# A six-layer attention kernel: value evacuation behind the GELU, key evacuation on VectorE, another schedule for the weight loads

## The chip, the cores and the metric

One Trainium2 chip, 8 cores, the same program on each. Every core takes one of the 8 sequences (256 tokens of width 128) and all the weights; nothing is exchanged between cores. The metric is the device time of the slowest core. Engines: TensorE (PE; PEld are its weight loads), VectorE (DVE), ScalarE (ACT), GpSimd (POOL), and SyncE (SP), which here issues nearly all DMAs.

## The reference, cut to what matters

An input block (a state-space mixer, `L0_attn`) is followed by six layers (`L0_ffn`) of local attention and a gated feed-forward part. The change lies in the six layers:

```python
def attn_layer(x, Wqkv, qs, ksc, Wo):          # 16 heads of 64, windows of 32
    q, k, v = jnp.split(x @ Wqkv, 3, -1)        # x is shift_tokens(x)
    q = l2norm(q) * qs
    k = l2norm(k) * ksc
    q = q * cos * scale + rotate_half(q) * sin * scale
    k = k * cos * inv + rotate_half(k) * sin * inv
    out = local_attention(q, k, v)              # softmax over own and previous window
    return out.transpose(0, 2, 1, 3).reshape(b, n, INNER) @ Wo

def ffn_layer(x, g, bln, W1, b1, W2, b2):
    xn = (x - mu) / jnp.sqrt(var + 1e-05) * g + bln
    a, gate = jnp.split(xn @ W1 + b1, 2, -1)
    return a * jax.nn.gelu(gate, approximate=False) @ W2 + b2

for i in range(6):
    x = attn_layer(shift_tokens(x), ...) + x
    x = ffn_layer(shift_tokens(x), ...) + x
```

## The kernel before

Two tiles of 128 tokens in each of 6 layers make 12 **units**, numbered n = 2 * layer + tile. The program of each engine is written out by hand as a loop over **bodies**: body n holds the projections of unit n, the attention of unit n-1 and the feed-forward part of unit n-2 (`live(...)` leaves out what does not exist in the first and last bodies). So there are 14 bodies, 0 to 13. In a body TensorE runs, in this order: values half 0 and score half 0 of unit n-1; gates and linear part of the FFN of n-2 (L1070); transposes of the query chunk 2 and the key chunk 3 of n-1 (L963); FFN output of n-2 (L1099); score half 1 (L996); transposed probabilities; projections of q and k of unit n (L928 to L930, in layer 0 L925) between the two attends (L1023) of n-1; output projection (L1045); values half 1 of n; normalisation of n-1.

What comes out of PSUM has to be evacuated. ScalarE copies the values into `v_odd` (`evac_v`, L1202), the transposed queries and keys into `qT` and `kT` (`evac_qk`, L1213), probabilities and outputs into `pT` and `oT`, and computes squares, GELU (`gelu`, L1265) and exponentials (`exps`, L1219). It loads one function table before the GELU and another after it (L187). VectorE finds the largest score (`largest_score`, L1356), subtracts it (`subtract`, L1364), adds the FFN's bias columns in even units (`full_bias`, L1396; the GELU and the product wait for them), forms the gated product (`hidden`, L1420), which FFN output waits for, the residuals (L1385, L1453), and the rotary products (`rotate`, L1342). GpSimd adds and scales the rotary halves and splits weights.

`v_even` is a copy of `v_odd` moved by 32 rows. SyncE makes it with four DMAs per unit (`even_values`, L750 and L753) once both halves of `v_odd` are written; the first attend of the unit waits for all four. Between them, on the same in-order queue, SyncE issues the weight pieces of later layers into two-deep buffers: `raw_piece` (q and k, 4 pieces of 256 KB a layer, L162), `v_piece` (2 of 256 KB, L167), `o_piece` (2 of 256 KB, L172), `w1_piece` (2 of 170.5 KB, L178), `w2_piece` (192 KB, L182). Each piece has a wait on the work that frees its buffer, and in front of it a wait that only sets its time: for instance `sync.wait_ge(proj_mm[1], n + 1)` holds the next piece until projection 1 of unit n is done. PSUM banks are taken in turn by tables (`turns`), and the wait for a bank's last reader is made by TensorE.

Of the kernel before, what the change touches and what calls it, by code (L numbers as in the profile page):

```python
# [26 lines left out]
P = 128  # L27
# [12 lines left out]
DEPTH, HEADS, DH, WIN = 6, 16, 64, 32  # L40
# [579 lines left out]
def build_layers(nc, ctx, sb, sem, psum, bank, ident, zeros_b, xt, out, ones_mean, eps_col, xs, wts, loaded, w_qk, w_v, w_o, w_1, w_2,  # L620
# [37 lines left out]
    proj_bank, tr_bank, a_bank, f_bank = bank[0:2], bank[4:6], bank[6], bank[7]  # L658
# [13 lines left out]
    proj_mm = sems("proj_mm", 4)  # L672
# [7 lines left out]
    qk_tr = sems("qk_tr", 4)  # L680
# [31 lines left out]
    def live(n):  # L712

        return 0 <= n < UNITS
# [24 lines left out]
    def layers_sync(sync):  # L739
        def even_values(n):  # L740

            t = n % 2
            sync.wait_ge(v_evac[0], n + 1)
            sync.wait_ge(v_evac[1], n + 1)
            if n >= 2:

                sync.wait_ge(pv_mm[1], n - 1)
            for half in range(2):
                r = slice(64 * half, 64 * half + 32)
                sync.dma_start(v_even[r, 2 * t:2 * t + 2, :, :], v_odd[r, 2 * t:2 * t + 2, :, :]).then_inc(ve_dma[t], 16)  # L750
                r = slice(64 * half + 32, 64 * half + 64)
                lo = max(2 * t, 1)
                sync.dma_start(v_even[r, lo:2 * t + 2, :, :], v_odd[r, lo - 1:2 * t + 1, :, :]).then_inc(ve_dma[t], 16)  # L753

        def raw_piece(layer, k):
            if layer < DEPTH:
                if layer == 2:
                    sync.wait_ge(proj_mm[k], 2)  # L760
                else:
                    sync.wait_ge(split_done[k], layer - 2)
                load_raw(sync, wts, loaded, w_qk, layer, k)

        def v_piece(layer, half):
            if layer < DEPTH:
                if layer >= 2:
                    sync.wait_ge(v_mm[1], 2 * (layer - 1))
                load_v(sync, wts, loaded, w_v, layer, half)

        def o_piece(layer, half):
            if layer < DEPTH:
                if layer >= 2:
                    sync.wait_ge(f_mm, N_F * (2 * layer - 3) + F_OUT)
                load_o(sync, wts, loaded, w_o, layer, half)

        def w1_piece(layer, half):
            if layer < DEPTH:
                if layer >= 2:
                    sync.wait_ge(f_mm, N_F * (2 * layer - 3) + F_LINEAR)  # L780
                load_w1(sync, wts, loaded, w_1, layer, half)

        def w2_piece(layer):
            if layer < DEPTH:
                if layer >= 2:
                    sync.wait_ge(f_mm, N_F * (2 * layer - 3) + F_DONE)
                load_w2(sync, wts, loaded, w_2, layer)

        sync.wait_ge(zeroed, ZEROED)
        for layer in range(DEPTH):  # L790
            n = 2 * layer
            if layer:
                sync.wait_ge(proj_mm[1], n + 1)
                raw_piece(layer + 2, 0)
                sync.wait_ge(proj_mm[3], n + 1)
                raw_piece(layer + 2, 1)
            sync.wait_ge(qk_tr[0], n + 1)
            v_piece(layer + 1, 0)
            sync.wait_ge(sc_mm[0], n + 1)
            even_values(n)  # L800
            v_piece(layer + 1, 1)
            sync.wait_ge(sc_mm[1], n + 1)
            o_piece(layer + 1, 0)
            n = 2 * layer + 1
            sync.wait_ge(proj_mm[1], n + 1)
            o_piece(layer + 1, 1)
            if layer == 0:
                raw_piece(2, 0)
                raw_piece(2, 1)
            sync.wait_ge(proj_mm[3], n + 1)  # L810
            raw_piece(layer + 2, 2)
            sync.wait_ge(qk_tr[0], n + 1)
            raw_piece(layer + 2, 3)
            sync.wait_ge(sc_mm[0], n + 1)
            even_values(n)
            w1_piece(layer + 1, 0)
            sync.wait_ge(sc_mm[1], n + 1)
            w1_piece(layer + 1, 1)
            w2_piece(layer + 1)
        for t in range(TILES):  # L820
            sync.wait_ge(y_out, t + 1)
            sync.dma_start(out[0, t * P:(t + 1) * P, :], res[:, t, :]).then_inc(stored, 16)
        sync.wait_ge(stored, 16 * TILES)
# [326 lines left out]
    def layers_scalar(act):  # L1150
# [106 lines left out]
        def gelu_table(n):  # L1257
            load_table(nc, act, GELU_SET)

        def gelu(n):  # L1260
            act.wait_ge(f_mm, N_F * n + F_GATES)
            act.wait_ge(bias_done[0], n // 2 + 1)
            for c in range(HC):
                rows = P if c < HC - 1 else HLAST
                ins = nc.scalar.activation(gl[0:rows, c, :], f_bank[0:rows, c * (P + 1):c * (P + 1) + P], ACT.Gelu,  # L1265
                                           bias=b1[0:rows, n // 2 % 2, HC + c:HC + c + 1])
            ins.then_inc(f_act, 1)
# [4 lines left out]
        for n in BODIES:  # L1272
            if live(n - 2):
                norm_root(n - 2)
            if live(n - 1):
                inverse_norms(n - 1, 1)
            if live(n - 2):
                gelu_table(n - 2)
            if live(n - 1):
                evac_v(n - 1, 0)  # L1280
            if live(n - 2):
                gelu(n - 2)
            if live(n - 1):
                evac_qk(n - 1, 2)
                evac_qk(n - 1, 3)
            if live(n - 2):
                exp_table(n - 2)
            if live(n - 1):
                exps(n - 1, 0)
            if live(n):  # L1290
                stage_high(n)
                split_high(n, 0)
            if live(n - 1):
                evac_p(n - 1, 0)
            if live(n):
                squares(n, 0)
                second_tile_copied(n)
            if live(n - 1):
                exps(n - 1, 1)
            if live(n):  # L1300
                squares(n, 1)
                split_high(n, 1)
            if live(n - 1):
                evac_p(n - 1, 1)
                evac_o(n - 1, 0)
            if live(n):
                squares(n, 3)
            if live(n - 1):
                evac_o(n - 1, 1)
            if live(n):  # L1310
                inverse_norms(n, 0)
                squares(n, 2)
                evac_v(n, 1)
            if live(n - 2):
                last_root(n - 2)
            if live(n - 1):
                norm_square(n - 1)
            if live(n):
                evac_qk(n, 1)
                evac_qk(n, 0)  # L1320

    def layers_vector(dve):
# [22 lines left out]
        def head_sums(n, k):  # L1345
            dve.wait_ge(squared[k], n + 1)
            if n:
                dve.wait_ge(rn_steps[k // 2], 2 * n)
            nc.vector.tensor_reduce(ss[:, 8 * k:8 * k + 8], sqr[:, k, :].rearrange("p (h d) -> p h d", d=DH), AX.X,  # L1349
                                    ALU.add).then_inc(summed[k], 1)  # L1350


        def largest_score(n, g):
# [104 lines left out]
        for n in BODIES:  # L1458
            if live(n - 2):
                norm_apply(n - 2)  # L1460
            if live(n - 1):
                largest_score(n - 1, 0)
            if live(n - 2):
                full_bias(n - 2, 0)
                full_bias(n - 2, 1)
                hidden(n - 2)
            if live(n - 1):
                subtract(n - 1, 0)
            if live(n - 2):
                residual2(n - 2)  # L1470
            if live(n):
                stage_low(n)
            if live(n - 1):
                largest_score(n - 1, 1)
                subtract(n - 1, 1)
            if live(n):
                rotate(n, 0)
            if live(n - 1):
                reciprocal(n - 1, 0)
                normalise(n - 1, 0)  # L1480
            if live(n):
                rotate(n, 1)
            if live(n - 1):
                reciprocal(n - 1, 1)
                normalise(n - 1, 1)
            if live(n):
                head_sums(n, 1)
                head_sums(n, 0)
                rotate(n, 3)
                head_sums(n, 3)  # L1490
            if live(n - 2):
                last_norm(n - 2)
            if live(n - 1):
                residual1(n - 1)
            if live(n - 2):
                last_sum(n - 2)
            if live(n):
                rotate(n, 2)
                head_sums(n, 2)
# [75 lines left out]
```

## Time and profile before

| | |
|---|---|
| median of 3 runs | 273.63 us (273.55 to 275.72) |
| the profiled execution | 273.78 us |
| its span on the slowest core (core 6) | 272.0 us |
| spans of all cores | 268.8 to 272.0 us |
| busy PE, DVE, ACT, POOL | 92%, 71%, 72%, 55% |
| transfers | 23.87 MB, mean 88 GB/s |

The time of the execution is 1.8 us longer than the span of the slowest core. The rest of the text compares spans and engine times within this one execution. Times in the timeline are microseconds from the start of the span of the core in question.

### The profile page before, as it was taken

What the parts mean: (1) busy time and instruction counts of PE and PEld (TensorE: products, weight loads), DVE (VectorE), ACT (ScalarE), POOL (GpSimd) and SP (SyncE); (2) the same over time, 40 slices, a digit from 0 to 9 for tenths busy, and PEclk for the clock granted to TensorE, in tenths of its full rate; (3) what the DMA queues carried; (4) which work ended last, traced back from release to release, by engine and by line L of the source; (5) the groups of instructions that cost most, each with busy time, mean ns of one, the idle gap of its engine ahead of it and who ended that gap; (6) DMA issues with size and microseconds to landing.
All of it is one profiled execution on the core that took longest, in us unless ns stands there. A gap on an engine that the chain in (4) does not pass through costs nothing.

```text
span 272.0 us, 10591 instructions; the slowest of 8 cores (268.8 to 272.0 us)
## 1 busy us (share of the span) xinstructions
PE 249.8 (92%) x4337; PEld 179.1 (66%) x4337; DVE 191.8 (71%) x386; ACT 194.8 (72%) x404; POOL 149.1 (55%) x171
## 2 busy tenths in 40 slices
PE   8998799989989988988989999899899899999784
PEld 3864245766767675666667668676776676777563
DVE  2798755948949777757769589588596795894423
ACT  3693547597696795795796895977967849759354
POOL 6500695673765754853845937758559267165000
PEclk9999999999999999999999999999999999999899
DMA  6997017446135164153164161430420601102000
GB/s 132 189 263 199 2 40 167 128 100 141 41 100 157 33 138 116 39 127 90 41 142 100 50 166 44 109 96 24 121 78 2 161 3 22 43 2 61 22 12 10
DMA packets 13999, 23.87 MB, mean 88 GB/s; under 512 B 2176, under 2 KB 6144, under 8 KB 13952
## 3 DMA queue, kind: packets, MB, share of 16 engines
q1 hardware_dynamic: 13808, 23.13, 34.7%
q8 instruction: 35, 0.57, 0.9%
q14 instruction: 12, 0.10, 0.1%
q10 hardware_dynamic: 144, 0.07, 0.1%
HBM read 17.47 MB, written 0.13 MB: 65 GB/s over the span
## 4 chain that ended last, share of the span: by engine, by line
PE 63%; ACT 12%; issue 7%; SPq 6%; DMA 4%; DVE 3%; POOL 3%; DVEq 0%; ACTq 0%; POOLq 0%
PE psum L963 15%; PE psum L1045 8%; PE psum L1023 8%; PE psum L952 6%; PE psum L928 4%; DMA wraw<-in_w_qk 4%; PE psum L996 4%; ACT L187 4%; PE psum L930 3%; PE psum L929 3%; PE psum L1070 3%; SPq L162 2%; PE psum L1099 2%; PE psum L1054 2%; ACT gl L1265 2%
## 5 line engine op out<-in xcount | busy, mean ns | idle before, releaser
L838 POOL TENSOR_TENSOR qk<-qk 128x512 f32<-128x512 f32 x48 | 61.4, 1281 | 34.3 <-DVE qk L1342 34.3
L1342 DVE TENSOR_TENSOR qk<-psum,tab 128x1024 f32<-128x1024 f32 x48 | 58.4, 1219 | 4.7 <-ACT sqr L1173 4.4
L861 POOL TENSOR_TENSOR qk<-qk,rn 128x512 f32<-128x512 f32 x48 | 49.1, 1044 | 9.0 <-ACT rn L1188 6.9
L831 POOL TENSOR_TENSOR wl<-wraw,wh 128x512 fp32r<-128x512 f32 x20 | 25.6, 1282 | 41.1 <-ACT wh L1158 41.1
L187 ACT ACT_TABLE_LOAD x29 | 37.2, 1283 | 1.7 <-PEq L1567 1.2
L1234 ACT COPY oT<-psum 128x512 f32<-128x512 f32 x24 | 14.1, 588 | 25.2 <-PE psum L963 24.6
L1349 DVE TENSOR_REDUCE ss<-sqr 128x8 f32<-128x512 f32 x48 | 31.4, 675 | 0.0
L1173 ACT ACTIVATE sqr<-psum 128x512 f32<-128x512 f32 x48 | 28.4, 593 | 3.8 <-PE psum L930 2.3
L1356 DVE TENSOR_REDUCE mx<-psum 128x8 f32<-128x512 f32 x24 | 16.6, 692 | 15.1 <-PE psum L996 14.8
L963 PE MATMUL psum<-first,qk 128*128 128x128 f32 x192 | 26.2, 276 | 0.6 <-POOL qk L861 0.6
L952 PE MATMUL psum<-wv,xs 128*64 128x512 f32 x96 | 26.0, 617 | 0.1
L1023 PEld LDWEIGHTS psum<-v_even,pT 64*32 64x32 f32 x768 | 16.6, 107 | 14.3 <-issue 8.8
L1023 PE MATMUL psum<-v_even,pT 64*32 64x65 f32 x768 | 20.7, 227 | 4.4 <-issue 2.4
L1202 ACT COPY v_odd<-psum 128x512 f32<-128x512 f32 x24 | 14.1, 587 | 14.4 <-PE psum L952 14.3
L1045 PE MATMUL psum<-oT,wo 128*128 128x128 f32 x192 | 24.2, 279 | 0.0
L1045 PEld LDWEIGHTS psum<-oT,wo 128*128 128x128 f32 x192 | 23.2, 193 | 0.1
L963 PEld LDWEIGHTS psum<-first,qk 128*128 128x128 f32 x192 | 21.5, 141 | 2.4 <-POOL qk L861 1.2
L1023 PE MATMUL psum<-v_odd,pT 64*32 64x65 f32 x768 | 21.5, 229 | 0.8 <-issue 0.8
L996 PE MATMUL psum<-kT,qT 64*32 64x64 f32 x1536 | 20.6, 224 | 0.5 <-ACT kT L1213 0.5
L996 PEld LDWEIGHTS psum<-kT,qT 64*32 64x32 f32 x1536 | 16.7, 105 | 5.6 <-issue 5.6
L1070 PE MATMUL psum<-fx,w 128*128 128x129 f32 (+1 forms) x144 | 19.1, 282 | 0.4 <-DVE fx L1408 0.4
L1420 DVE SCALAR_TENSOR_TENSOR hd<-psum,b,gl 128x128 f32<-128x128 f32 (+1 forms) x36 | 10.4, 344 | 11.6 <-ACT gl L1265 11.6
(167 smaller groups left out, 496.3 us busy)
## 6 DMA issues: line engine op xcount, KB each, us to landing
wraw<-in_w_qk SPq DMA_DIRECT2D x24, 256.0 KB, 4.3
v_even<-v_odd SPq DMA_DIRECT2D x36, 130.0 KB, 2.4
wv<-in_w_v SPq DMA_DIRECT2D x12, 256.0 KB, 3.3
wo<-in_w_o SPq DMA_DIRECT2D x12, 256.0 KB, 3.7
w<-in_w SPq DMA_DIRECT2D x12, 170.5 KB, 3.1
w<-in_w SPq DMA_DIRECT2D x6, 192.0 KB, 3.7
v_even<-v_odd SPq DMA_DIRECT2D x12, 65.0 KB, 2.0
pr<-in_rope SPq DMA_DIRECT2D x1, 256.0 KB, 6.6
```

What stands on the lines that cost most here:

```text
L187: act.add_instruction(mybir.InstLoadActFuncSet(name=nc.get_next_instruction_name(), act_func_set_id=table_set, ins=[], outs=[]))
L838: nc.gpsimd.tensor_tensor(c, c, s[:, :, ::-1, :], ALU.add).then_inc(rope_added[k], 1)
L861: nc.gpsimd.tensor_tensor(h, h, w, ALU.mult).then_inc(qk_done[k], 1)
L952: mm = nc.tensor.matmul(proj_bank[b][64 * half:64 * half + 64, :], xs[:, 2 * layer, t * P + 64 * s:t * P + 64 * s + 64], wv[:, layer % 2, ...
L963: mm = nc.tensor.transpose(tr_bank[b][:, m * P:(m + 1) * P], blocks(m), ident[:, :])
L996: mm = nc.tensor.matmul(score_bank[b][32 * j:32 * j + 32, 256 * g + 64 * m:256 * g + 64 * m + 64], qT[rows, t, 4 * g + m, WIN * j:WIN * j ...
L1023: mm = nc.tensor.matmul(score_bank[b][32 * j:32 * j + 32, m * VW:(m + 1) * VW], pT[rows, t, 4 * g + m, WIN * j:WIN * j + WIN], v[rows, 2 * ...
L1045: mm = nc.tensor.matmul(f_bank[:, 0:P], wo[:, layer % 2, k, :], oT[:, k, :], start=(k == 0), stop=(k == PAIRS - 1), skip_group_check=True)
L1070: mm = nc.tensor.matmul(dst[0:rows, c * (P + 1):c * (P + 1) + width], w1[:, layer % 2, first_col + c * P:first_col + c * P + rows], fx[:, ...
L1173: nc.scalar.activation(sqr[:, k, :], proj_bank[PJ["qk", n, k][0]], ACT.Square).then_inc(squared[k], 1)
L1342: nc.vector.tensor_tensor(qk[:, k, :, :].rearrange("p w (h d) -> p w h d", d=DH), src, table, ALU.mult).then_inc(roped[k], 1)
L1349: nc.vector.tensor_reduce(ss[:, 8 * k:8 * k + 8], sqr[:, k, :].rearrange("p (h d) -> p h d", d=DH), AX.X, ALU.add).then_inc(summed[k], 1)
```

## The change

Three things are changed.

1. On ScalarE the GELU comes ahead of `evac_v(n - 1, 0)`, which stood ahead of it.
2. `evac_qk(n - 1, 3)`, the last key chunk, leaves ScalarE; VectorE makes it with a `tensor_copy` right behind `hidden`. On VectorE `subtract(n - 1, 0)` moves from behind `hidden` to right behind `full_bias(n - 2, 0)`.
3. On SyncE the weight pieces have other waits and another order. The first layer has a list of its own. In the later ones, q/k pieces 0, 1 and 2 of the layer after next are issued in the even body: piece 0 behind the second attend, 1 and 2 behind the output projection, and piece 3 in the odd body behind its output projection. Output weights come behind the second attend and the output projection of the odd body; the W1 pieces at its end, ahead of `even_values`; W2 and the second value piece behind `even_values`.

```diff
@@ layers_sync
         sync.wait_ge(zeroed, ZEROED)
-        for layer in range(DEPTH):
+
+        sync.wait_ge(proj_mm[3], 1)
+        v_piece(1, 0)
+        v_piece(1, 1)
+        sync.wait_ge(qk_tr[0], 1)
+        o_piece(1, 0)
+        o_piece(1, 1)
+        even_values(0)
+        sync.wait_ge(qk_tr[3], 1)
+        w1_piece(1, 0)
+        w1_piece(1, 1)
+        w2_piece(1)
+        sync.wait_ge(f_mm, F_OUT)
+        raw_piece(2, 0)
+        raw_piece(2, 1)
+        sync.wait_ge(qk_tr[0], 2)
+        raw_piece(2, 2)
+        raw_piece(2, 3)
+        even_values(1)
+        for layer in range(1, DEPTH):
             n = 2 * layer
-            if layer:
-                sync.wait_ge(proj_mm[1], n + 1)
-                raw_piece(layer + 2, 0)
-                sync.wait_ge(proj_mm[3], n + 1)
-                raw_piece(layer + 2, 1)
+            sync.wait_ge(pv_mm[1], n)
+            raw_piece(layer + 2, 0)
+            sync.wait_ge(f_mm, N_F * (n - 1) + F_OUT)
+            raw_piece(layer + 2, 1)
+            raw_piece(layer + 2, 2)
             sync.wait_ge(qk_tr[0], n + 1)
             v_piece(layer + 1, 0)
-            sync.wait_ge(sc_mm[0], n + 1)
             even_values(n)
+            sync.wait_ge(qk_tr[3], n + 1)
             v_piece(layer + 1, 1)
-            sync.wait_ge(sc_mm[1], n + 1)
+            n = 2 * layer + 1
+            sync.wait_ge(pv_mm[1], n)
             o_piece(layer + 1, 0)
-            n = 2 * layer + 1
-            sync.wait_ge(proj_mm[1], n + 1)
+            sync.wait_ge(f_mm, N_F * (n - 1) + F_OUT)
             o_piece(layer + 1, 1)
-            if layer == 0:
-                raw_piece(2, 0)
-                raw_piece(2, 1)
-            sync.wait_ge(proj_mm[3], n + 1)
-            raw_piece(layer + 2, 2)
+            raw_piece(layer + 2, 3)
             sync.wait_ge(qk_tr[0], n + 1)
-            raw_piece(layer + 2, 3)
-            sync.wait_ge(sc_mm[0], n + 1)
+            w1_piece(layer + 1, 0)
+            w1_piece(layer + 1, 1)
             even_values(n)
-            w1_piece(layer + 1, 0)
-            sync.wait_ge(sc_mm[1], n + 1)
-            w1_piece(layer + 1, 1)
+            sync.wait_ge(qk_tr[3], n + 1)
             w2_piece(layer + 1)
@@ layers_scalar
             if live(n - 2):
                 gelu_table(n - 2)
+                gelu(n - 2)
             if live(n - 1):
                 evac_v(n - 1, 0)
-            if live(n - 2):
-                gelu(n - 2)
-            if live(n - 1):
                 evac_qk(n - 1, 2)
-                evac_qk(n - 1, 3)
             if live(n - 2):
                 exp_table(n - 2)
@@ layers_vector
+        def evac_qk(n, k):
+            g, t, par = k // 2, n % 2, n // 2 % 2
+            dve.wait_ge(qk_tr[k], n + 1)
+            if n >= 2:
+
+                dve.wait_ge(sc_mm[g], n - 1)
+            src = tr_bank[TR["qk", n, k][0]].rearrange("p (m s) -> p m s", m=4)
+            dst = kT[:, par, 4 * g:4 * g + 4, WIN + t * P:WIN + (t + 1) * P] if k % 2 else qT[:, t, 4 * g:4 * g + 4, :]
+            nc.vector.tensor_copy(dst, src).then_inc(qk_evac[k], 1)
...
             if live(n - 2):
                 full_bias(n - 2, 0)
+            if live(n - 1):
+                subtract(n - 1, 0)
+            if live(n - 2):
                 full_bias(n - 2, 1)
                 hidden(n - 2)
             if live(n - 1):
-                subtract(n - 1, 0)
+                evac_qk(n - 1, 3)
             if live(n - 2):
                 residual2(n - 2)
```

Three places in the order of the instructions, before and now. Line numbers of the changed kernel are larger by 10 to 21 for the same statement.

ScalarE around the GELU of a body, before (`gl` is the GELU's result, L187 the table loads, `pr` the probabilities):

```order
L187 ACT_TABLE_LOAD
L1202 COPY v_odd<-psum 128x8x64
L1265 ACTIVATE gl<-psum,b 128x128 x2
L1265 ACTIVATE gl<-psum,b 85x128
L1213 COPY qT<-psum 128x512
L1213 COPY kT<-psum 128x4x128
L187 ACT_TABLE_LOAD
L1219 ACTIVATE pr<-pr 128x512
```

The same in the change:

```order
L187 ACT_TABLE_LOAD
L1278 ACTIVATE gl<-psum,b 128x128 x2
L1278 ACTIVATE gl<-psum,b 85x128
L1215 COPY v_odd<-psum 128x8x64
L1226 COPY qT<-psum 128x512
L187 ACT_TABLE_LOAD
L1232 ACTIVATE pr<-pr 128x512
```

The value copy stands behind the GELU, and the key copy is gone from between the two table loads.

VectorE in a body with an odd unit's FFN, before (`mx` is the largest score, `hd` the gated product, `xs` the layer state, `xl` its low part):

```order
L1408 SCALAR_TENSOR_TENSOR fx<-psum,cols,fr 128x128
L1356 TENSOR_REDUCE mx<-psum 128x8
L1420 SCALAR_TENSOR_TENSOR hd<-psum,b,gl 128x128 x2
L1420 SCALAR_TENSOR_TENSOR hd<-psum,b,gl 85x128
L1364 TENSOR_TENSOR pr<-psum,mx 128x2x4x64
L1453 SCALAR_TENSOR_TENSOR xs<-psum,cols,xs 64x128 x2
L1330 TENSOR_TENSOR xl<-xs,xh 128x128
```

The same in the change:

```order
L1429 SCALAR_TENSOR_TENSOR fx<-psum,cols,fr 128x128
L1377 TENSOR_REDUCE mx<-psum 128x8
L1385 TENSOR_TENSOR pr<-psum,mx 128x2x4x64
L1441 SCALAR_TENSOR_TENSOR hd<-psum,b,gl 128x128 x2
L1441 SCALAR_TENSOR_TENSOR hd<-psum,b,gl 85x128
L1371 COPY kT<-psum 128x4x128
L1474 SCALAR_TENSOR_TENSOR xs<-psum,cols,xs 64x128 x2
L1340 TENSOR_TENSOR xl<-xs,xh 128x128
```

The subtraction stands ahead of the gated product, and where it stood is the copy of the keys.

SyncE over the two bodies of one layer, before, from one unit's `even_values` on (`wraw` are q/k pieces, `w<-in_w 128x341` W1 and `128x384` W2):

```order
L750 DMA v_even<-v_odd 32x1040
L753 DMA v_even<-v_odd 32x520
L167 DMA wv<-in_w_v 128x512
L172 DMA wo<-in_w_o 128x512 x2
L162 DMA wraw<-in_w_qk 128x512 x2
L750 DMA v_even<-v_odd 32x1040
L753 DMA v_even<-v_odd 32x1040
L750 DMA v_even<-v_odd 32x1040
L753 DMA v_even<-v_odd 32x1040
L178 DMA w<-in_w 128x341 x2
L182 DMA w<-in_w 128x384
L162 DMA wraw<-in_w_qk 128x512 x2
```

The same in the change:

```order
L750 DMA v_even<-v_odd 32x1040
L753 DMA v_even<-v_odd 32x520
L167 DMA wv<-in_w_v 128x512
L172 DMA wo<-in_w_o 128x512 x2
L162 DMA wraw<-in_w_qk 128x512
L178 DMA w<-in_w 128x341 x2
L750 DMA v_even<-v_odd 32x1040
L753 DMA v_even<-v_odd 32x1040
L750 DMA v_even<-v_odd 32x1040
L753 DMA v_even<-v_odd 32x1040
L182 DMA w<-in_w 128x384
L162 DMA wraw<-in_w_qk 128x512 x3
```

The W1 pieces stand ahead of the odd unit's four copies, and one q/k piece of the odd body has moved to the even one.

## Rows read from the trace of the kernel before

**Rows 1.** The page: TensorE's busy time.

```profile
PE 249.8 (92%) x4337; PEld 179.1 (66%) x4337; DVE 191.8 (71%) x386; ACT 194.8 (72%) x404; POOL 149.1 (55%) x171
```

**Rows 2.** Spans of three cores, granted TensorE clock.

```profile
core 0: 268.8 us, clock 1.000
core 1: 271.7 us, clock 1.000
...
core 6: 272.0 us, clock 0.994
```

**Rows 3.** Waits, core 6: us in total, times, longest us.

```profile
PEld psum L1023 <- issue: 9.4, 15, 1.5
...
PE psum L1099 <- DVE hd L1420: 6.8, 10, 0.8
```

**Rows 4.** Timeline of PE, body 9: start, us, line, [idle <-releaser].

```profile
190.73 1.59 PE L1070 MATMUL psum<-fx,w 128*128 128x128 f32 x12
...
193.91 0.91 PE L1099 MATMUL psum<-hd,w 128*128 128x128 f32 x6 [0.62 <-DVE hd L1420]
...
194.96 0.86 PE L996 MATMUL psum<-kT,qT 64*32 64x64 f32 x64
195.90 0.66 PE L963 MATMUL psum<-first,pr 128*128 128x128 f32 x4
```

**Rows 5.** Timeline of ACT, body 9.

```profile
190.11 1.28 ACT L187 ACT_TABLE_LOAD   x1
191.41 0.59 ACT L1202 COPY v_odd<-psum 128x512 f32<-128x512 f32 x1
191.89 0.88 ACT L1265 ACTIVATE gl<-psum,b 128x128 f32<-128x128 f32 x3
...
195.22 0.63 ACT L1219 ACTIVATE pr<-pr 128x512 f32<-128x512 f32 x1
```

**Rows 6.** Timeline of DVE, body 9.

```profile
190.84 0.69 DVE L1356 TENSOR_REDUCE mx<-psum 128x8 f32<-128x512 f32 x1 [0.71 <-PE psum L996]
192.90 0.86 DVE L1420 SCALAR_TENSOR_TENSOR hd<-psum,b,gl 128x128 f32<-128x128 f32 x3 [1.37 <-ACT gl L1265]
193.68 0.68 DVE L1364 TENSOR_TENSOR pr<-psum,mx 128x512 f32<-128x512 f32 x1
```

**Rows 7.** Timelines of PE, DVE and ACT, body 6.

```profile
134.99 1.38 PE L1070 MATMUL psum<-fx,w 128*128 128x129 f32 x10
...
135.96 0.22 DVE L1396 TENSOR_TENSOR b<-psum,cols 128x2 f32<-128x2 f32 x2 [0.17 <-PE psum L1070]
...
135.66 0.59 ACT L1202 COPY v_odd<-psum 128x512 f32<-128x512 f32 x1
136.28 0.87 ACT L1265 ACTIVATE gl<-psum,b 128x128 f32<-128x128 f32 x3
```

**Rows 8.** Last copy for `v_even` in body 6, its landing, and the first attend.

```profile
138.81 0.59 SPq L753 DMA_DIRECT2D v_even<-v_odd  x1
...
DMA to landing us min/median/max: 2.4/2.4/2.4
...
142.35 0.25 PE L1023 MATMUL psum<-v_even,pT 64*32 64x65 f32 x2
```

**Rows 9.** Timeline of PE, core 1: stop within body 4's second attend.

```profile
106.09 0.24 PE L1023 MATMUL psum<-v_even,pT 64*32 64x65 f32 x1 [2.15 <-issue]
```

**Rows 10.** Core 6: such stops in bodies 4, 5 and 11.

```profile
106.39 0.24 PE L1023 MATMUL psum<-v_even,pT 64*32 64x65 f32 x1 [1.32 <-issue]
...
126.53 0.25 PE L1023 MATMUL psum<-v_even,pT 64*32 64x65 f32 x2 [1.12 <-issue]
...
238.63 0.21 PE L1023 MATMUL psum<-v_odd,pT 64*32 64x65 f32 x1 [0.25 <-issue]
```

**Rows 11.** DMA queue q8, core 1, 102 to 105 us: packets, MB, share.

```profile
q8 instruction: 1, 0.02, 5.0%
```

**Rows 12.** DMA queue q8, core 6, 236 to 237.2 us.

```profile
q8 instruction: 1, 0.02, 4.6%
```

## The prediction

> **What bounds the kernel now.** I read the page first. TensorE is busy for 249.8 of 272.0 us, the other engines for little over 70% or less [rows 1]; that is a kernel whose time is TensorE's work plus the stops in it, and only a shorter stop can give time back. The waits then say what the stops are. Two kinds lead: FFN output (L1099) waits for the gated product on VectorE, 10 times, 6.8 us in all, and the attends (L1023) stand with "issue" as the cause, 9.4 us on the weight-load side of TensorE, where nothing that the profile shows was waited for [rows 3]. The third view is the spans of the cores: core 0 needs 268.8 us and core 6 needs 272.0 for the same program [rows 2], so about 3 us of the metric are not in the program's order but in something that hits cores unequally.
>
> The first kind I follow in one body with an odd unit's FFN, body 9. FFN output starts at 193.91 after a stop of 0.62 us that ended with `hidden` on VectorE [rows 4]; that began at 192.90, after 1.37 us of idling for the GELU [rows 6]; the GELU began at 191.89 on ScalarE, directly behind the value copy that started at 191.41 behind the table load [rows 5]. So the chain is gates, GELU, product, output, with a value copy in front of the GELU.
>
> The second kind: within the second attend of body 4 TensorE stands for 1.32 us on core 6 and 2.15 us on core 1 [rows 9, 10]; in body 5 for 1.12, and in body 11, where no weights are loaded any more, for 0.25 [rows 10]. No wait stands between those matmuls in the program. What the DMA view has there is one transfer of 16 KB on the instruction queue: on core 1 it took 5.0% of 16 engines times 3 us, 2.4 us [rows 11]; on core 6 in body 11, with nothing beside it, 4.6% of 16 times 1.2 us, 0.88 us [rows 12]. The longer fetch goes with the longer stop. An attend is 64 matmuls with 64 weight loads in under 1 us, so it eats instructions fastest.
>
> That TensorE waits for its own instructions is my reading of these rows. The Trainium skill ("Runtime: NRT & Kernel Launch", Instruction fetch mechanics) speaks against it: crossing a 16 KiB block of instructions is "mostly hidden". By it the stops would have another cause, and new times for the weight loads would be worth nothing; that is rival B below. On how a fetch could get long, the skill ("DMA: Bandwidth & Descriptors", Queues, rings and completion order) says that each DMA engine takes turns between its queues, packet by packet; the 2.4 against 0.88 us agree with it.
>
> **GELU ahead of the value copy.** How early can the GELU start? The gates must be done. In body 6 VectorE's bias, which waited for just that, starts 135.96 - 134.99 = 0.97 us behind the FFN's first matmul [rows 7]. In body 9 this gives 190.73 + 0.97 = 191.70 [rows 4] against 191.89: **0.19 us earlier**. The table load, over at 191.39, would allow 0.5 [rows 5]; that is the other bound. With the GELU, product and output move by 0.2, since TensorE idles there. In even units the GELU also waits for the bias: in body 6 that ends at 136.18 and the GELU begins at 136.28, while the value copy ended long before [rows 7]. There the copy was filling a wait and nothing is gained: 0.
>
> A second gain is behind it. ScalarE then has one copy less between the GELU and the table load for the exponentials. In body 9: GELU 191.70 to 192.58, value copy and query copy at the half microsecond that separates copies back to back [rows 5], table load from about 193.6, exponentials at 194.9 and not 195.22. The probabilities' transposes started at 195.90, 0.08 behind the end of the scores at 194.96 + 0.86 = 195.82 [rows 4]; the exponentials ended at 195.85 [rows 5]. Both now end by 195.63, so of the 0.08 some 0.06 goes too. An odd body gains 0.25 us. There are five (bodies 3, 5, 7, 9, 11; in body 13 no value copy is left): **-1.3 us**; bounds -0.9 (0.19 each) and -2.4 (0.48 each). In even bodies ScalarE does the value copy behind the GELU in the place of the key copy, so exponentials stay where they are.
>
> **Keys on VectorE, the subtraction ahead.** The subtraction takes 0.68 us [rows 6]. In body 9 it fits between 191.53 and the product at about 192.7, where VectorE idled 1.37 us. In body 6 it stands between the two bias pairs, 136.18 to 136.86; the second pair ends near 137.1, the GELU at 137.15 [rows 7]: it fits with less than 0.1 to spare, and costs up to 0.1 in five bodies if not; I take 0. The key copy on VectorE has no row of its own. Bounds: 0.59, a copy of this size on ScalarE [rows 5], and 0.69, VectorE's longest pass over such a tile of PSUM [rows 6]; I take 0.68, the nearest operation on the same engine. Behind the product it ends at 193.58 + 0.68 = 194.3 in body 9's old times, and the scores that read `kT` start at 194.96 [rows 4]: 0.6 us of cover, which FFN output gives. Only body 1 has no FFN and thus no cover; there the copy is on the path with 0.1 more than now: **+0.1**.
>
> **Values come later.** This is the price. `even_values` starts when the second half of `v_odd` is written. In body 6 that write goes from 135.66 - 136.25 to behind the GELU, 137.07 - 137.66: 1.4 us later; in body 9 from 192.0 to 193.1, 1.1 us later. What was left over? In body 6 the last of the four copies is issued at 138.81, lands 2.4 us later at 141.2, and the attend starts at 142.35 [rows 8]: 1.14 us. This is the smallest of the units; read in the same way in the others it is 1.3 to 2.2. So body 6 would be 0.26 late. Against that, the W1 piece that followed the copies at once now precedes them by 3 us, and the copies have the DMA engines to themselves. Over all bodies I take **+0.2**; bounds 0, and 0.5 in each of the 11.
>
> **Weight loads.** Their bytes and number are the same, and all are issued more than a body before their use, q/k pieces half a body before, so lateness of weights costs 0. What moves is contention. Before, in body 4, three W pieces and two q/k pieces were issued between the copies and the second attend. Now it is one W2 piece, and the q/k pieces wait for the end of that attend. In body 5 two of the three weight pieces and a q/k piece leave that stretch, and one value piece stays. If both stops on core 6 shrank to the 0.25 of body 11 that is 1.32 + 1.12 - 0.5 = -1.9; if the remaining piece does as much harm, 0; if a fetch meets the q/k pieces at their new place, a stop like core 1's 2.15 could come instead, +0.8. I take two thirds: **-1.3**. Core 1, 0.3 us behind in span [rows 2], stands to gain more (2.15 in body 4 alone), so core 6 stays slowest.
>
> **Sum**, on core 6: 272.0 - 1.3 + 0.1 + 0.2 - 1.3 = 269.7 us. The execution took 1.8 us over the span (273.78), which gives 271.5; it lay 0.15 over the median of 273.63, so **271.4 us**, 0.8% faster.
>
> **Rivals.**
> - B, the new times for weights give nothing: the stops are due to something else, or the one piece that is left in the stretch suffices. For it: core 1 and core 6 have the same program and differ by 0.8 in the same stop. Only the GELU's part is left, -1.0 in all: 272.6.
> - C, contention goes altogether. For it: the stop with no weights about is 0.25, and core 0 with the same loads ends 3.2 us ahead of core 6. -1.3 and -1.9, and no value late: 270.3.
> - D, slower: the first attend waits for `v_even`. Place: the four copies, which go out one after another through SyncE and land 2.4 us behind the last. It decides where less than 1.4 (even bodies) or 1.1 us (odd) was left over. Body 6 has 1.14, most have more, which speaks against it. If SyncE or the landing is slower by 0.5 us than before, about 0.4 us is lost in each of 11 bodies, +4.4, against -2.6 gained: 275.4.
> - E, no net change: stops come back beside the q/k pieces, now three in a row at the output projection, where the next score (64 and 64 instructions) is near. -1.0 and +0.9: 273.5.
>
> **Chances.** Forecast 0.38 (271.4, give or take 0.6), B 0.26, C 0.20, D 0.10, E 0.06. Leaving out D and the lower half of C, the range is 269.9 to 273.9. About 1% is what a measurement can tell from no change. Faster by over 1% means under 270.9: nearly all of C and some 0.4 of the forecast's lower half, 0.34. Slower by over 1% is over 276.4 and needs D at more than its price: 0.06. The rest, 0.60, is within 1%.
>
> **What would show it.** In odd bodies the stop before L1099 falls from 0.62 to about 0.4 and in even bodies stays where it is, up to 0.8 [rows 3]; the table load before the exponentials ends 0.3 us earlier in odd bodies. VectorE's key copy is 0.6 to 0.7 us and no matmul of the scores waits for it after body 1. The first attend has `v_even` 0 to 1 us before its start. The stops within the second attends of bodies 4 and 5 sum to about 1.1 us on the slowest core, not 2.4, and the cores lie closer together. The forecast is wrong if attends wait for the copies in many bodies, if the stops move elsewhere, or if the GELU starts as late as before because the gates, not the value copy, held it.

## The result and the profile after

The changed kernel took **277.33 us** (median of 4 runs, 277.1 to 277.64) against 273.63; the ratio (of the means of the runs) is 1.012, 95% interval 1.008 to 1.016. It is slower, by a little over 1%, and outside the forecast range of 269.9 to 273.9. The time of the kernel before moves between chips and hours (medians of 273.6 to 276.2 us in this study), so from here on each ratio is against its own runs of the kernel before.

The profile was taken on all cores; here the page's first lines and the spans, which answer to [rows 1, 2]:

```profile
span 275.7 us, 10583 instructions; the slowest of 8 cores (271.7 to 275.7 us)
PE 249.2 (90%) x4337; PEld 179.8 (65%) x4337; DVE 200.4 (73%) x398; ACT 187.5 (68%) x392; POOL 149.0 (54%) x171
```

```profile
core 3: 275.7 us, clock 0.986
core 4: 271.7 us, clock 1.000
...
core 6: 274.2 us, clock 1.000
```

TensorE's work is the same and its stops are longer, on every core: the mean span went from 270.1 to 273.5 us. The page's group of the attends, and lines of the chain of waits on core 3 (start, us, what), name the new stop. In the chain of the kernel before there was no `v_even` at all.

```profile
L1036 PE MATMUL psum<-v_even,pT 64*32 64x65 f32 x768 | 20.5, 227 | 9.6 <-DMA v_even<-v_odd 7.9
```

```profile
195.51 3.28 DMA v_even<-v_odd
...
214.65 3.64 DMA v_even<-v_odd
```

The first attend of a unit now waits for the copies that make `v_even`, 8 times and 7.9 us on core 3. As means over the eight cores in us, worked out from each unit's attend:

| | before | after |
|---|---|---|
| waits ahead of first attends, units 1 to 10 | 0.0 | 6.1 |
| the same, unit 11 | 1.1 | 1.5 |
| stops within attends ("issue") | 3.0 | 1.8 |
| body 12, from its first score to the next FFN | 17.8 | 18.5 |

In unit 11 the wait before was for VectorE's subtraction on seven of the eight cores; now it is for the copies on all. The other waits are in units 1, 2, 3, 6, 7, 8 and 9 (0.6 to 1.1 us in the mean each); units 4, 5 and 10 have nearly none. That uneven pattern is the clue. Unit 9 on core 3 (timelines of ACT, SP and PE, then the landing of the third and of the fourth copy):

```profile
212.24 0.58 ACT L1215 COPY v_odd<-psum 128x512 f32<-128x512 f32 x1
...
214.03 0.58 SPq L750 DMA_DIRECT2D v_even<-v_odd  x1
214.65 0.58 SPq L753 DMA_DIRECT2D v_even<-v_odd  x1
...
218.49 0.25 PE L1036 MATMUL psum<-v_even,pT 64*32 64x65 f32 x2 [0.97 <-DMA v_even<-v_odd]
...
DMA to landing us min/median/max: 2.4/2.4/2.4
...
DMA to landing us min/median/max: 3.6/3.6/3.6
```

The third copy lands at 216.4 like any before. The fourth needs 1.2 us more and lands at 218.3; the attend follows. Of the 64 completion marks that the four copies give, 63 had come by 217.1 and one came at 218.3: one of the 16 DMA engines was late. The DMA view of 215.8 to 217.2 us on the same core has what that engine did:

```profile
q1 hardware_dynamic: 155, 0.27, 81.1%
q8 instruction: 1, 0.02, 5.2%
```

One 16 KB packet of instructions, 5.2% of 16 times 1.4 us, **1.2 us** long. The copies' large packets are 4 KB and mostly 0.2 to 0.3 us. In the kernel before, the same unit's four copies on core 6 (210.8 to 215.2 us) ran with no instruction packet among them; it came at 215.5, after they had landed:

```profile
q1 hardware_dynamic: 273, 0.64, 67.7%
issues: line engine op xcount, KB each, median us to landing
v_even<-v_odd SPq DMA_DIRECT2D x4, 130.0 KB, 2.4
```

The same holds on all cores. In units 1 to 10 of the changed kernel 49 of the 80 first attends wait (by over 0.15 us). In all 49 a 16 KB instruction packet started after the last copy was issued and before the last mark came, and in none of the other 31. With such a packet the last mark came 3.0 to 4.2 us behind the last issue, without one 2.0 to 2.5. Where units 4, 5 and 10 met no packet, 0.4 to 0.8 us lay between the last mark and the attend. Unit 11 is another case: no packet fell among its copies on any core, the last mark came at 2.3 to 2.4 us, and the attend waited 1.4 to 1.8 us all the same. There the copies are simply late.

The parts of the change that were meant to work do. Body 9 after, on core 3 (timelines of PE, ACT and DVE), answers to [rows 4 to 6]:

```profile
194.36 0.91 PE L1112 MATMUL psum<-hd,w 128*128 128x128 f32 x6 [0.43 <-DVE hd L1441]
...
192.35 0.87 ACT L1278 ACTIVATE gl<-psum,b 128x128 f32<-128x128 f32 x3 [0.31 <-PE psum L1083]
...
195.48 0.63 ACT L1232 ACTIVATE pr<-pr 128x512 f32<-128x512 f32 x1
...
194.13 0.68 DVE L1371 COPY kT<-psum 128x512 f32<-128x512 f32 x1
```

The GELU is held by the gates and no longer by a copy, the stop before FFN output is 0.43 and not 0.62, and the key copy takes 0.68 us on VectorE, over before the scores need it.

### The profile page after: what moved, and what is told of

The parts are those of the page before. It is cut to its first block, busy times and chain, and to the rows that moved or that the text cites. A ratio compares the mean times of both kernels' runs of the same rounds, so it can differ in the third digit from the quotient of the medians.

```text
span 275.7 us, 10583 instructions; the slowest of 8 cores (271.7 to 275.7 us)
## 1 busy us (share of the span) xinstructions
PE 249.2 (90%) x4337; PEld 179.8 (65%) x4337; DVE 200.4 (73%) x398; ACT 187.5 (68%) x392; POOL 149.0 (54%) x171
## 4 chain that ended last, share of the span: by engine, by line
PE 59%; DMA 13%; SPq 11%; ACT 5%; issue 5%; POOL 3%; DVE 2%; ACTq 0%; DVEq 0%; POOLq 0%
PE psum L976 12%; DMA v_even<-v_odd 10%; PE psum L1058 8%; PE psum L965 8%; PE psum L1036 8%; PE psum L1009 4%; PE psum L1083 4%; SPq L750 3%; SPq L162 3%; DMA wraw<-in_w_qk 3%; ACT gl L1278 3%; PE psum L941 3%; PE psum L943 2%; PE psum L942 2%; PE psum L1067 2%
## 5 line engine op out<-in xcount | busy, mean ns | idle before, releaser
L1058 PE MATMUL psum<-oT,wo 128*128 128x128 f32 x192 | 25.4, 289 | 0.0
L1058 PEld LDWEIGHTS psum<-oT,wo 128*128 128x128 f32 x192 | 24.4, 203 | 0.0
L1239 ACT COPY pT<-psum 128x512 f32<-128x512 f32 x24 | 14.1, 587 | 13.5 <-PE psum L976 13.2
```

The source lines that it names most:

```text
L1058: mm = nc.tensor.matmul(f_bank[:, 0:P], wo[:, layer % 2, k, :], oT[:, k, :], start=(k == 0), stop=(k == PAIRS - 1), skip_group_check=True)
```

## The experiments

The theory, called F below: the value copy is late by a GELU, so the four `v_even` copies overlap with the fetch of TensorE's next instruction block; that block holds one DMA engine for 0.9 to 1.8 us (the packets of the changed kernel's trace), and the last piece of the copies waits behind it. Rivals: the new times of the weights delay the copies (W), the key copy on VectorE costs (K), the copies are simply too late, whatever is fetched (L).

**1. The GELU alone.** To the kernel before, in `layers_scalar`:

```diff
                 gelu_table(n - 2)
+                gelu(n - 2)
             if live(n - 1):
                 evac_v(n - 1, 0)
-            if live(n - 2):
-                gelu(n - 2)
-            if live(n - 1):
                 evac_qk(n - 1, 2)
                 evac_qk(n - 1, 3)
```

> The kernel before with one part of the change: the GELU ahead of the value copy on ScalarE. Theory F (the late value copy lets the four v_even copies overlap with TensorE's 16 KB instruction fetch, which holds one DMA engine for 1.0 to 1.8 us; the last of 64 completions comes that much later and the first attend waits): the waits ahead of the first attend come back without any other part, about 0.8 us in 6 or 7 of 12 units, and the time is 276 to 279 us (the key copy is still between the two table loads, so the exponentials are late by 0.5 us in even bodies too). Rival W (the new times of the weight loads delay the copies): with the old weight times the copies land as fast as before, at most 0.3 us late in some units, and the time is 272.5 to 275.

Measured: 282.12 us against 276.08, ratio **1.023** (1.017 to 1.029). Waits of core 6 (us in total, times, longest), and body 8 on PE:

```profile
PE psum L1023 <- DMA v_even<-v_odd: 5.9, 6, 1.5
...
PE psum L963 <- ACT pr L1219: 4.1, 11, 0.4
```

```profile
180.88 0.33 PE L963 MATMUL psum<-first,pr 128*128 128x128 f32 x1 [0.38 <-ACT pr L1219]
```

This part alone brings the waits, with the old weight times: 4.4 us in units 1 to 10 in the mean of the cores. W falls as their cause. The time is above the 276 to 279 I had expected. Without the key copy moved there is a second price: value, query and key copy all stand between the GELU and the table load, the exponentials come late and the transposes wait 0.38 us in 11 bodies.

**2. The keys alone** (VectorE's `evac_qk`, the subtraction ahead).

```diff
@@ layers_scalar
                 evac_qk(n - 1, 2)
-                evac_qk(n - 1, 3)
@@ layers_vector
                 full_bias(n - 2, 0)
+            if live(n - 1):
+                subtract(n - 1, 0)
+            if live(n - 2):
                 full_bias(n - 2, 1)
                 hidden(n - 2)
             if live(n - 1):
-                subtract(n - 1, 0)
+                evac_qk(n - 1, 3)
```

> The kernel before with one part of the change: last key chunk copied by VectorE, subtraction ahead of the gated product. Theory F: value copies leave when they did, no wait ahead of the first attend; the exponentials come 0.5 us earlier in every body, the 0.08 us wait of odd bodies goes: 272.5 to 273.7 us. Rival K (the key copy on VectorE is what costs): scores wait for kT in most bodies by over 0.2 us, 275 us or more.

Measured: 274.86 against 276.08, ratio **0.996** (0.993 to 1.000). The time is above the 272.5 to 273.7 I had expected, beside a kernel before that ran slower too. No first attend of units 1 to 10 waits. K falls; the part is worth a little: the waits of the transposes for the exponentials, 0.5 us a core in all before, are gone.

**3. The weight times alone** (`layers_sync` of the changed kernel in the kernel before).

```diff
@@ layers_sync, odd body
-            sync.wait_ge(proj_mm[3], n + 1)
-            raw_piece(layer + 2, 2)
             sync.wait_ge(qk_tr[0], n + 1)
-            raw_piece(layer + 2, 3)
-            sync.wait_ge(sc_mm[0], n + 1)
-            even_values(n)
             w1_piece(layer + 1, 0)
-            sync.wait_ge(sc_mm[1], n + 1)
             w1_piece(layer + 1, 1)
+            even_values(n)
+            sync.wait_ge(qk_tr[3], n + 1)
             w2_piece(layer + 1)
...
```

> The kernel before with one part of the change: the new order and waits of the weight loads. Theory F: the value copies leave as before, ahead of the instruction fetch, and no first attend waits; the stops within second attends of bodies 4 and 5 shrink on the slow cores from over 1 us to 0.5 to 0.8: 271.5 to 273.5 us. Rival W: the weights delay the v_even copies and the first attend waits, 275 us or more.

Measured: 273.36 against 276.08, ratio **0.990** (0.987 to 0.994). The stops of bodies 4 and 5 on core 6, beside [rows 10] with 1.32 and 1.12:

```profile
104.57 0.24 PE L1036 MATMUL psum<-v_even,pT 64*32 64x65 f32 x1 [0.77 <-issue]
...
124.16 0.25 PE L1036 MATMUL psum<-v_even,pT 64*32 64x65 f32 x2 [0.56 <-issue]
```

Stops within attends fell from 3.0 us in the mean of the cores to 1.7, and body 2 gained 0.2 beside its stop. This part alone gives 1.0%, more than the 0.8% forecast for the whole change.

**4. The values back.** The changed kernel with `evac_v(n - 1, 0)` ahead of the GELU again.

```diff
                 gelu_table(n - 2)
-                gelu(n - 2)
             if live(n - 1):
                 evac_v(n - 1, 0)
+            if live(n - 2):
+                gelu(n - 2)
+            if live(n - 1):
                 evac_qk(n - 1, 2)
```

> The changed kernel with the value copy put back ahead of the GELU (keys on VectorE, subtraction ahead, new weight times stay). Theory F: the waits ahead of the first attend go, 6 to 7 us come back from the changed kernel; 271 to 273 us, the best so far. Rivals W and K: still 275 us or more.

Measured: 272.85 against 276.08, ratio **0.990** (0.987 to 0.993), the waits gone from units 1 to 10 (under 0.1 us in all); a second time 0.987 (0.983 to 0.990, run 11). An instruction packet started between the last issue and the last mark in 21 of 80 cases here too, but only one attend waited: it takes both, late copies and a packet among them. One moved line separates 1.2% slower from 1% faster.

**5. TensorE's instructions shifted by half a block.** This tells F from L. In the changed kernel, at the very start:

```diff
-        keep_busy(bank[7], 10)
+        keep_busy(bank[7], 8)
+        for _ in range(64):
+            nc.tensor.matmul(bank[7][0:32, 0:64], zeros_b[0:64, 0:32], zeros_b[0:64, 0:64], start=True, stop=True, skip_group_check=True)
```

> The changed kernel, with 2 of the 10 keep-busy matmuls at TensorE's start replaced by 64 tiny ones that write nothing anyone reads: TensorE's later instructions stand 126 places further on, about half of a 16 KB block, and no work, wait or transfer of the six layers is changed. Theory F (collision of the late copies with the block fetch): the pattern of units changes. In the changed kernel units 1, 2, 3, 6, 7, 8 and 9 wait ahead of their first attend and 4, 5, 10 and 11 do not; shifted by half a block at least two of 4, 5 and 10 wait by over 0.5 us in the mean of the cores, and at least three of the seven no longer do. Theory L (the copies are simply too late, the fetch is incidental): the same units wait by the same amounts. Time 275 to 279 us on either.

Measured: 282.61 against 274.41, ratio 1.028 (1.019 to 1.038). Waits ahead of first attends, means over the cores:

| unit | 1 | 2 | 3 | 4 | 5 | 6 | 7 | 8 | 9 | 10 | 11 |
|---|---|---|---|---|---|---|---|---|---|---|---|
| changed kernel | 1.1 | 0.8 | 0.8 | 0 | 0.1 | 0.7 | 1.1 | 0.9 | 0.6 | 0 | 1.5 |
| shifted | 0 | 0 | 1.2 | 0.9 | 1.0 | 0.6 | 0 | 0.1 | 1.0 | 1.0 | 2.8 |

Units 4, 5 and 10 wait now, 1, 2, 7 and 8 no longer: the waits go with the place of the block boundary, and L falls for units 1 to 10. (The expectation counts unit 11 among those that did not wait; it did, by 1.5 us, and there L holds.) Unit 10 on core 6: first its attend, then the instruction packet among its copies (233.5 to 236.2 us; 2.9% of 16 times 2.7 us is 1.25 us).

```profile
236.37 0.25 PE L1038 MATMUL psum<-v_even,pT 64*32 64x65 f32 x2 [1.16 <-DMA v_even<-v_odd]
```

```profile
q8 instruction: 1, 0.02, 2.9%
```

The time is above the 275 to 279 I had expected, but not because of the waits: waits and stops of all attends sum to 9.6 us, against 9.4 in the changed kernel. Two other things differ. The edit itself changes the start: the 64 small matmuls, in place of two longer ones, take 2.0 to 2.3 us on four cores and 3.6 us on cores 2, 3, 4 and 7. On these four the granted clock was at the 1.2 GHz level and rose to 2.4 GHz only at 13.5 to 14.0 us, against 5.1 to 7.2 in the changed kernel. The first attend of unit 0 starts 3.0 us later in the mean. And a packet met unit 11's copies, which were late already; body 12 and what follows it took 2.4 us more, with the clock at its lower level for a stretch on every core (last section). So this run says where the waits go, and nothing on what a boundary's place costs.

**6. Values half 0 on VectorE.** What F recommends: the GELU directly behind its table, and the values early. In the changed kernel (VectorE's own `evac_v`, with the same waits, is left out here):

```diff
@@ layers_scalar
                 gelu(n - 2)
             if live(n - 1):
-                evac_v(n - 1, 0)
                 evac_qk(n - 1, 2)
@@ layers_vector
                 norm_apply(n - 2)
             if live(n - 1):
+                evac_v(n - 1, 0)
                 largest_score(n - 1, 0)
```

> The changed kernel, but values half 0 are copied by VectorE, behind the normalisation and ahead of the largest score, and the GELU stands directly behind its table load. The copy then starts about 1.2 us earlier than before the change. Theory F: both gains without the price: no wait ahead of first attends, gain of the GELU kept; 0.3 to 0.5 us per odd body less than with the values put back, 270.5 to 272.5 us, ratio 0.98 to 0.99. Rival D2: the largest score and all behind it on VectorE are late by the copy, product and FFN output too; no better than the kernel before.

Measured: 270.0 against 274.41, ratio **0.986** (0.978 to 0.994); a second time (run 10) 271.86 against 276.22, **0.984** (0.982 to 0.987). Body 9, core 3, timelines of DVE and ACT:

```profile
185.87 0.35 DVE L1440 SCALAR_TENSOR_TENSOR fx<-psum,cols,fr 128x128 f32<-128x128 f32 x1 [0.95 <-ACT fr L1258]
186.14 0.68 DVE L1383 COPY v_odd<-psum 128x512 f32<-128x512 f32 x1
186.94 0.69 DVE L1388 TENSOR_REDUCE mx<-psum 128x8 f32<-128x512 f32 x1
...
187.80 0.87 ACT L1278 ACTIVATE gl<-psum,b 128x128 f32<-128x128 f32 x3 [0.30 <-PE psum L1083]
```

The value copy ends at 186.8, a microsecond before the GELU even starts, and the largest score behind it begins 0.1 us after it. First attends of units 1 to 10 wait 0.0 us.

**7. The same with both key and query copies on ScalarE**, and the subtraction behind the product again. Against the kernel before, which also gets the new weight times and `evac_v` on VectorE (left out here):

```diff
@@ layers_scalar
                 gelu_table(n - 2)
+                gelu(n - 2)
             if live(n - 1):
-                evac_v(n - 1, 0)
-            if live(n - 2):
-                gelu(n - 2)
-            if live(n - 1):
                 evac_qk(n - 1, 2)
                 evac_qk(n - 1, 3)
```

> The kernel before with the new weight times and values half 0 on VectorE; both key and query copies stay on ScalarE and the subtraction behind the product. Exponentials then gain less in odd bodies than in the version with keys on VectorE (the last key copy is held by its transposes). Theory F: no wait ahead of first attends, 0.2 us gained per odd body for the GELU: 271 to 273 us.

Measured: 271.6 against 274.41, ratio 0.992 (0.988 to 0.995). Transposes of the probabilities wait for the exponentials, 1.4 us a core in all (0 in run 6). By that the key copy on VectorE is worth having once the GELU is early; the times agree with it, but their intervals overlap.

**8. The shift of run 5 in the kernel of run 4.**

> The kernel with the values put back ahead of the GELU, with the same shift of TensorE's instructions by half a block. The stops within second attends stood in bodies 4, 5 and 11 in every kernel so far. Theory F says these stops are TensorE out of instructions, so they move to other bodies, or go, and the copies, which land before the fetch or have 1.5 us to spare, still hold no attend up: 271.5 to 274 us. Rival: the stops are of another cause and stay in bodies 4, 5 and 11.

Measured: 274.68 against 274.41, ratio 1.003 (0.999 to 1.006). The stops moved: bodies 4, 5 and 11, which had them in every unshifted kernel, have next to none, and bodies 2, 7, 8 and 10 have them. On core 0, body 7:

```profile
161.37 0.21 PE L1038 MATMUL psum<-v_odd,pT 64*32 64x65 f32 x1 [0.68 <-issue]
```

So these stops go with the place in TensorE's instructions, as they must if TensorE has run out of them. The second half of the expectation held but for two cores: core 2 waited 0.9 us for the copies of unit 4. The time is just above the 271.5 to 274 expected. The stops sum to 1.7 us against 1.9 in run 4; what was lost lies at the start, where the edit puts the first attend at 45.9 us in the mean against 45.1, and at 49.0 on core 4, whose clock rose at 13.4 us.

**9. The changed kernel with the old weight times.**

> The changed kernel with the weight loads in the order and at the times of the kernel before (GELU ahead, keys on VectorE stay). Theory F: the waits ahead of first attends stay, in units 1, 2, 3 and 6 to 9, about 6 us in all, and the stops of second attends in bodies 4 and 5 are back: 277 to 281 us, 1.5 to 2.5% over before, more than with the new weight times. Rival W: without the new weight times the waits go, and the time is that of the kernel before.

Measured: 283.64 against 276.22, ratio 1.025 (1.021 to 1.029). Waits ahead of first attends of units 1 to 10 are 7.1 us in the mean, stops within attends 3.7. The new weight times were worth 1.3% inside the change too, and hid part of its price. The time was above my 281. Of the 5.7 us by which the mean span is over the changed kernel's, waits and stops are 3.1; five cores also had a stretch at the 1.2 GHz level between 105 and 137 us, which no core of the changed kernel's trace had.

**10 and 11. Runs 6 and 4 again, side by side.**

> The version with values half 0 on VectorE once more, beside the next one on the same chip: 0.982 to 0.989 of the kernel before.

> The version with the value copy put back ahead of the GELU once more: 0.986 to 0.993 of the kernel before, and 1 to 1.5 us over the version with values half 0 on VectorE, from five odd bodies of 0.2 us and the smaller stop of the last ones.

Measured: 271.86 and 272.91 us against 276.22, ratios 0.984 (0.982 to 0.987) and 0.987 (0.983 to 0.990). The kernel of runs 6 and 10 had the lower ratio both times (0.986 and 0.984 against 0.990 and 0.987), by 1.05 us here, but the intervals overlap; that it beats the kernel before is shown, that it beats run 11's is likely.

## Why the prediction was wrong, point by point

- **What bounds the kernel**: right. TensorE's work plus stops; no other engine mattered in any run.
- **The GELU in odd units**, forecast 0.25 us a body, 1.3 in all: right in kind, too small. The stops before FFN output fell from 6.7 to 5.8 us in the mean of the cores, 0.2 in each odd body, as forecast. The second gain was 0.1 a body and not 0.06, and run 2 has it from the key copy alone. From one last attend to the next, waits and stops of the attends taken off, the five odd bodies took 0.3 to 0.5 us less, 2.1 in all. Even bodies with an FFN gained nothing by it; 0.3 us in body 2 is there with the new weight times alone (run 3: 0.2).
- **Keys on VectorE**, forecast 0.68 us and covered: right, 0.68; one wait, in body 1.
- **Weight loads**, forecast -1.3 on the slowest core: right in size (run 3: -1.3 us in the mean of the cores; bodies 4 and 5 of core 6 from 2.44 to 1.33). The time of run 3 fell by 2.7 us, more than the stops explain. In the changed kernel itself the stops fell by 1.1 in the mean. That the stops belong to places in TensorE's instructions is shown by run 8. The Trainium skill ("Runtime: NRT & Kernel Launch", Instruction fetch mechanics), by which crossing a block is mostly hidden, does not hold for this program: up to 2.15 us at a crossing [rows 9].
- **Values come later**, forecast +0.2 us: this step failed. Measured is 6.1 us in units 1 to 10 and 0.4 more in unit 11. The delay of the copy was right: against the FFN's first matmul it starts 1.37 us later in even bodies and 1.05 in odd ones (cores 3 and 6), where 1.4 and 1.1 were forecast. The error is in the sentence that with the W1 piece gone "the copies have the DMA engines to themselves". They had shared them with weights before, which cost little, and now share one with an instruction block: the last mark comes 3.0 to 4.2 us behind the last issue and not 2.0 to 2.5. I took the time from copy to landing, 3.9 to 5.0 us, as a property of the copies; it was a property of the moment. Moving them by 1.4 us moved them onto a transfer that I had found myself, in the second kind of stop, and had weighed as a harm to TensorE only and not to its neighbours on the same engine. I had also read the spare time on core 6 alone: body 6 had 0.35 us left on core 1 and 0.55 on core 3, not 1.14. And in body 12 the delay alone made the copies late, without any packet. The rule I had quoted (the Trainium skill, "DMA: Bandwidth & Descriptors", Queues, rings and completion order) is that each engine takes turns between its queues, packet by packet. The trace agrees: the 16 KB packet took 1.2 us, and one mark of unit 9 on core 3 came 1.2 us behind the others.
- **Rival D** had the right place, but its mechanism was a slower SyncE or landing, at 0.4 us in each of 11 bodies, and its chance 0.10 rested on body 6 being the tightest. Body 6 is one of the few that hardly wait (0.1 us): more spare time in the other bodies was no protection, a collision in seven of eleven units decided.
- **The sum**, mean of the cores, attend to attend: +6.1 for values in units 1 to 10 and +0.4 in unit 11, -2.1 in odd bodies, -1.1 stops, -0.3 in body 2, +0.3 behind the last attend (where the clock was lower on four cores instead of two) make +3.3; the mean span rose by 3.4. The forecast had +0.2 in the place of +6.5; its other terms lie within 1 us of what was measured.

## What to carry to other kernels

When a transfer is issued later, look in the DMA view at what else is on the queues at its new time, instruction fetches too: the last of its completion marks decides, and one long packet on one of 16 engines is enough. When instructions are put at the start to shift a program, look at what they do to the start itself before reading the total time. Spare time read from the trace holds for the old moment alone. If a copy stands in front of a critical step on one engine, try it on an engine that idles at that time (run 6) before putting it behind that step.

## What was not expected of the hardware

- One instruction packet of 0.9 to 1.8 us on one of 16 engines is enough to put off the last completion mark of four copies by 0.9 us and more, and which unit it meets depends on where TensorE's program stands. 126 instructions at the start moved waits and stops to other bodies (runs 5 and 8) and left their sums nearly alone (9.4 and 9.6 us; 1.9 and 1.7 us). The times of these two runs rose for another reason, the edit at the start.
- In these traces the granted clock fell in the last attention body on more cores where TensorE had waited much longer there. With a wait of 1.1 us in unit 11 (before) two of eight cores had a stretch at the 1.2 GHz level behind that attend; with 1.5 us (after) four; with 2.8 us (run 5) all eight. It is loose: run 1, with 1.0 us, had four, and run 3, with 1.1, none. Core 0 of run 5, by stretches (us, PE busy, PEld, DVE, ACT, POOL, PEclk, DMA share, GB/s):

```profile
0.00:250.00 250.00, 232.03 (x4114) 166.76 (x4115) 190.55 (x372) 175.41 (x368) 148.33 (x171) 1.00 0.36 93
258.00:264.80 6.80, 6.04 (x87) 5.07 (x86) 2.45 (x7) 2.15 (x5) 0.00 (x0) 0.50 0.01 2
```

The body there, its longer wait included, took 21.0 us in the mean of run 5's cores and 17.8 in the kernel before, so part of run 5's and of the changed kernel's time is this. That the wait causes the fall was not tried by itself.
